# Three of four token groups of the output projection, residual, norm and transposition moved from the start of self-attention into the last tiles of cross-attention

**Trace summary.** The page is one execution under the profiler, slowest core; times in us unless marked ns, Lnnn a source line. Parts: engine busy times, 40 slices in busy tenths (PEclk is TensorE's granted clock), DMA queues, the critical chain, the costliest instruction groups (busy, mean ns, idle before and its releaser), DMA issues. The chain is left out here.

```text
span 1202.3 us, 41464 instructions
## 1 busy us (share of the span) xinstructions
PE 1073.3 (89%) x18314; PEld 717.8 (60%) x18314; DVE 805.1 (67%) x1435; ACT 642.3 (53%) x774; POOL 526.0 (44%) x630
## 2 busy tenths in 40 slices
PE   4479899999999999999999999987666699999996
PEld 2146566666666666666666666655545567777775
DVE  7887677887778787878787888783469751111115
ACT  5136566666666666666666666656352133333331
POOL 8796354655465546554655465610383310000001
PEclk8689899999999999999999999999887789999999
DMA  6976866665566567655765666440100000000001
GB/s 249 291 221 183 232 211 200 199 186 182 183 189 206 177 193 204 192 175 178 203 208 169 196 204 195 142 111 3 38 1 1 1 1 18 19 18 17 19 16 35
DMA packets 62866, 164.25 MB, mean 137 GB/s; under 512 B 7904, under 2 KB 18784, under 8 KB 62560
## 3 DMA queue, kind: packets, MB, share of 16 engines
q1 hardware_dynamic: 62688, 161.64, 43.8%
HBM read 117.88 MB, written 43.54 MB: 134 GB/s over the span
## 5 line engine op out<-in xcount | busy, mean ns | idle before, releaser
L620 ACT ACTIVATE probs<-score 128x1024 f32<-128x1024 f32 (+1 forms) x416 | 426.0, 1024 | 245.0 <-PE score L822 241.6
L654 DVE TENSOR_REDUCE mx<-maxps 128x2 f32<-128x802 f32 (+1 forms) x512 | 485.9, 986 | 78.6 <-PE maxps L804 76.9
L839 PE MATMUL pvps<-probs,v 128*17 128x128 f32 x6656 | 226.6, 274 | 0.4 <-issue 0.4
L521 POOL CAST kparts<-kf 128x400 bf16<-128x400 f32 (+1 forms) x128 | 68.0, 531 | 307.1 <-ACT kf L584 302.5
L822 PEld LDWEIGHTS score<-qc,kst 64*128 64x128 bf16 x6656 | 122.1, 96 | 126.5 <-ACT probs L620 83.6
L822 PE MATMUL score<-qc,kst 64*128 64x64 bf16 x6656 | 171.3, 192 | 25.2 <-ACT probs L620 19.7
L804 PE MATMUL maxps<-kst,qc 64*64 64x401 bf16 (+1 forms) x2048 | 170.2, 354 | 13.5 <-DVE mx L654 13.4
L839 PEld LDWEIGHTS pvps<-probs,v 128*17 128x17 f32 x6656 | 162.9, 97 | 12.3 <-issue 1.2
L1462 DVE SCALAR_TENSOR_TENSOR acc<-ps_dn,swe,acc 128x128 f32<-128x128 f32 x128 | 36.0, 344 | 171.9 <-PE ps_dn L1500 154.3
L1396 ACT ACTIVATE hT<-ps_up 128x512 f32<-128x512 f32 x128 | 76.0, 598 | 139.2 <-PE ps_up L1511 139.0
L789 PE MATMUL misc<-wv,ctxT 128*128 128x128 f32 (+1 forms) x832 | 126.8, 291 | 3.2 <-DVE v L684 1.8
(11 more groups left out here) (171 smaller groups left out, 769.8 us busy)
## 6 DMA issues: line engine op xcount, KB each, us to landing
kst<-k_scr SPq DMA_DIRECT2D x192, 400.2 KB, 5.2
k_scr<-kparts SPq DMA_DIRECT2D x32, 1200.8 KB, 5.1
ctxT<-in_ctxT SPq DMA_DIRECT2D x32, 800.5 KB, 6.1
kst<-in_mask SPq DMA_DIRECT2D x1, 3202.0 KB, 13.1
q_scr<-qc SPq DMA_DIRECT2D x6, 384.0 KB, 7.0
qc<-q_scr SPq DMA_DIRECT2D x6, 384.0 KB, 8.3
wup<-in_w_up SPq DMA_DIRECT2D x8, 256.0 KB, 2.8
wdn<-in_w_dn SPq DMA_DIRECT2D x8, 256.0 KB, 3.1
```

The costliest lines, as they stand in the source:

```text
L620: nc.scalar.activation(probs[tile % NPR][0:n, :], score[0:n, :, :].rearrange("k a c -> k (a c)"), ACT.Exp).then_inc(exp_done, 1)
L654: nc.vector.tensor_reduce(mx2[:, chunk, 2 * quad:2 * quad + 2], maxps[s % 2][:, :, 0:MCH[chunk][1]], AX.X, ALU.max).then_inc(max_red, 1)
L839: last = nc.tensor.matmul(pvps[32 * g:32 * g + VW, r * P:(r + 1) * P], v[p][0:n, t, pair, :], moving[:, pair, :, :], start=(t == 0 and r = ...
```

**Starting point.**

| what | value |
|---|---|
| time, median of 3 runs | 1206.57 us (1204.02 to 1207.99) |
| the profiled execution: its own time | 1204.14 us |
| the profiled execution: its span | 1202.3 us |
| PE busy / DVE busy / ACT busy / POOL busy, share of the span | 89% / 67% / 53% / 44% |
| mean granted TensorE clock | 0.958 |
| last write to `att` in cross-attention | at 852.37 us of the span |
| first instruction of self-attention on TensorE | at 855.99 us |

**Computes.**

```python
x = x + xattn(layernorm(x), ctx, ctx, mask)          # softmax attention, ends in o @ Wo.T + bo
h = layernorm(x)                                     # input of self-attention
q  = silu(h + h @ Wq.T + bq) + 0.5                   # then divided by its norm per head
ks = silu(h + h @ Wk[k].T + bk[k]) + 0.5             # k = 0, 1, the same
vs = h + h @ Wv[k].T + bv[k]
state = prod_k(ks[k].T @ vs[k])                      # per batch and head
x = x + (layernorm(q @ state) * g + b) @ Wo.T + bo
x = x + layernorm(moe(layernorm(x)))                 # 8 experts, top 2
```

**Patch.** For groups 0 to 2, transposition of `att`, projection by `x_wo`, residual, statistics, normalisation and transposition to `xnT` are done at positions 399 to 411 of cross-attention, in the PSUM banks of the row maxima and in the context buffers that are no longer used. `xnT` now lies in the memory of `kparts`. Self-attention begins with group 3 alone, and the fused projection of the first tiles is issued ahead of group 3's output projection. The general path (`Else`) does the same work after its last batch. In the diff, calls and counts that only follow from this are left out.

```diff
+NE = 3
+EARLY_PE = {399: (("att", 0), ("att", 1)), 401: (("wo", 0),), 403: (("att", 2),), 404: (("wo", 1),), 406: (("wo", 2),),
+            408: (("xn", 0), ("xn", 1)), 410: (("xn", 2),)}
+EARLY_ACT = {400: (("att", 0),), 401: (("att", 1),), 404: (("att", 2),), 409: (("xn", 0),), 410: (("xn", 1),),
+             411: (("xn", 2),)}
+EARLY_DVE = {401: (("sum", 0),), 403: (("norm", 0),), 404: (("sum", 1),), 406: (("norm", 1),), 407: (("sum", 2),),
+             409: (("norm", 2),)}
...
-        kparts = sb("kparts", [P, 3, SKP], BF16)
+        kparts = keep["kparts"]
...
+        e_att_bank = (maxps[0][:, 0, :], maxps[1][:, 1, :], maxps[0][:, 0, :])
+        e_wo_bank = maxps[0][:, 1, :]
+        e_xn_bank = (maxps[1][:, 0, :], maxps[1][:, 1, :], maxps[1][:, 0, :])
+        e_part = lambda a, g: a[:, 512 * g:512 * g + 512]
+        e_tiles = lambda g: range(4 * g, 4 * g + 4)
...
+            for g in range(NE):
+                pool.wait_ge(e_var, 4 * g + 4)
+                mine = slice(4 * g, 4 * g + 4)
+                nc.gpsimd.tensor_tensor(query.rstd[:, mine], query.mv[:, mine, 1], query.eps_t[:, mine], ALU.add)\
+                    .then_inc(e_eps, 1)
+                pool.wait_ge(e_eps, g + 1)
+                nc.gpsimd.tensor_tensor(query.rstd[:, mine], query.rstd[:, mine], query.expo[:, mine], ALU.pow)\
+                    .then_inc(e_rstd, 1)
...
+            def early(kind, g):
+
+                if kind == "att":
+                    if g == 0:
+                        act.wait_ge(late_in, LATE)
+                        act.wait_ge(v_done, NB * 4)
+                    act.wait_ge(e_attT_ps, g + 1)
+                    nc.scalar.activation(e_part(ctxT[0], g), e_att_bank[g], ACT.Identity, bias=w["x_bv"][:, 0:1])\
+                        .then_inc(e_attT, 1)
+                else:
+                    if g == 0:
+                        act.wait_ge(k_scr_in, NB * 16)
+                    act.wait_ge(e_xnT_ps, g + 1)
+                    nc.scalar.activation(e_part(xnT, g), e_xn_bank[g], ACT.Copy).then_inc(e_xnT, 1)
 
...
+                    for kind, g in EARLY_ACT.get(pos, ()):
+                        early(kind, g)
...
+            def early(kind, g):
+
+                if kind == "sum":
+                    if g == 0:
+                        dve.wait_ge(xb_done, 1)
+                        dve.wait_ge(v_done, NB * 4)
+                    dve.wait_ge(e_wo_ps, g + 1)
+                    nc.vector.tensor_tensor(x_sb[:, 4 * g:4 * g + 4, :], e_wo_bank.rearrange("p (t d) -> p t d", d=D),
+                                            x_sb[:, 4 * g:4 * g + 4, :], ALU.add).then_inc(e_sum, 1)
+                    dve.wait_ge(e_sum, g + 1)
+                    for t in e_tiles(g):
+                        nc.vector.bn_stats(query.stats[:, t, :], x_sb[:, t, :]).then_inc(e_stat, 1)
+                    dve.wait_ge(e_stat, 4 * g + 4)
+                    for t in e_tiles(g):
+                        nc.vector.bn_aggr(query.mv[:, t, :], query.stats[:, t, :]).then_inc(e_var, 1)
+                else:
+                    dve.wait_ge(e_rstd, g + 1)
+                    for t in e_tiles(g):
+                        last = nc.vector.tensor_scalar(ctxT[1][:, t * P:(t + 1) * P], x_sb[:, t, :],
+                                                       query.mv[:, t, 0:1], query.rstd[:, t:t + 1],
+                                                       ALU.subtract, ALU.mult)
+                    last.then_inc(e_xn, 1)
...
+            def early(kind, g):
+
+                if kind == "att":
+                    if g == 0:
+                        pe.wait_ge(max_red, NB * 16)
+                        pe.wait_ge(late_in, LATE)
+                    elif g == 2:
+                        pe.wait_ge(e_attT, 1)
+                    pe.wait_ge(att_done, 16 * g + 16)
+                    for t in e_tiles(g):
+                        last = nc.tensor.transpose(e_att_bank[g][:, (t % 4) * P:(t % 4 + 1) * P],
+                                                   att[:, t * P:(t + 1) * P], ident[:, :])
+                    last.then_inc(e_attT_ps, 1)
+                elif kind == "wo":
+                    pe.wait_ge(e_attT, g + 1)
+                    if g:
+                        pe.wait_ge(e_sum, g)
+                    for t in e_tiles(g):
+                        last = nc.tensor.matmul(e_wo_bank[:, (t % 4) * P:(t % 4 + 1) * P],
+                                                ctxT[0][:, t * P:(t + 1) * P], w["x_wo"][:, :], start=True, stop=True)
+                    last.then_inc(e_wo_ps, 1)
+                else:
+                    pe.wait_ge(e_xn, g + 1)
+                    if g == 1:
+                        pe.wait_ge(e_attT, 2)
+                    elif g == 2:
+                        pe.wait_ge(e_xnT, 1)
+                    for t in e_tiles(g):
+                        last = nc.tensor.transpose(e_xn_bank[g][:, (t % 4) * P:(t % 4 + 1) * P],
+                                                   ctxT[1][:, t * P:(t + 1) * P], ident[:, :])
+                    last.then_inc(e_xnT_ps, 1)
 
             pe.wait_ge(w_in, 48)
...
-                for g in range(NG):
-                    n = rnd * NG + g
+                for g in range(NG) if rnd else (NG - 1,):
+                    n = nth(rnd, g)
...
-            for g in range(NG):
-                out_of_psT(g, part(attT, g), bias=w["x_bv"][:, 0:1])
-            for g in range(2):
-                out_of_psT(NG + g, part(xnT, g))
...
+            dve.wait_ge(m_done, 1)
+            nc.vector.tensor_tensor(x_sb[:, grp(NG - 1), :], psM[1][:, :].rearrange("p (t d) -> p t d", d=D),
+                                    x_sb[:, grp(NG - 1), :], ALU.add).then_inc(m_evac, 1)
+            dve.wait_ge(m_evac, 1)
+            statistics(0, NG - 1, lambda t: x_sb[:, t, :])
...
+                    normalise(0, NG - 1, lambda t: x_sb[:, t, :], xn1)
...
-            for g in range(NG):
-                into_psT(g, lambda t: att[:, cols(t)], g)
-                if g:
-                    into_psM(0, attT, w["x_wo"][:, :], g - 1, g)
-            into_psM(0, attT, w["x_wo"][:, :], NG - 1, NG)
-            def project(g):
-                for t in tiles(g):
-                    pe.wait_ge(t_evac, NG + g + 1)
-                    if t >= 2:
-                        pe.wait_ge(y_done, t - 1)
-                    nc.tensor.matmul(q_of(t)[:, 0:QK], xnT[:, cols(t)], wsum[:, 0:QK], start=True, stop=True)
-                    if t >= 2:
-                        pe.wait_ge(v_copied, t - 1)
-                    nc.tensor.matmul(v_of(t)[:, 0:VV], xnT[:, cols(t)], wsum[:, QK:QK + VV], start=True, stop=True)\
-                        .then_inc(p_done, 1)
-
+            def project(t):
+                if t >= 2:
+                    pe.wait_ge(y_done, t - 1)
+                nc.tensor.matmul(q_of(t)[:, 0:QK], xnT[:, cols(t)], wsum[:, 0:QK], start=True, stop=True)
+                if t >= 2:
+                    pe.wait_ge(v_copied, t - 1)
+                nc.tensor.matmul(v_of(t)[:, 0:VV], xnT[:, cols(t)], wsum[:, QK:QK + VV], start=True, stop=True)\
+                    .then_inc(p_done, 1)
+
+            into_psT(0, lambda t: att[:, cols(t)], NG - 1)
             pe.wait_ge(wsum_done, 1)
-            for g in range(NG):
-                pe.wait_ge(n_done, g + 1)
-                into_psT(NG + g, lambda t: xn1[:, t, :], g)
-                if g:
-                    project(g - 1)
-            project(NG - 1)
+            for t in range(2):
+                project(t)
+            pe.wait_ge(t_evac, 1)
+            for t in tiles(NG - 1):
+                last = nc.tensor.matmul(psM[1][:, cols(t % GT)], attT[:, cols(t)], w["x_wo"][:, :], start=True, stop=True)
+            last.then_inc(m_done, 1)
+            for t in range(2, 2 * GT):
+                project(t)
+            pe.wait_ge(n_done, 1)
+            into_psT(1, lambda t: xn1[:, t, :], NG - 1)
+            for t in range(2 * GT, NT):
+                if t == 3 * GT:
+                    pe.wait_ge(t_evac, 2)
+                project(t)
             for g in range(NG):
                 pe.wait_ge(k_ready, g + 1)
-                into_psT(2 * NG + g, lambda t: y[:, t, 0:D], g)
...
+            "kparts": kparts, "xnT": kparts[:, :, :].rearrange("p s n -> p (s n)")[:, 0:2 * TOK].bitcast(F32),
```

More of the change, by code:

```diff
@@ L288, in cross_attention @@
     q_scr, k_scr, ident, ident_b, att = (keep[n] for n in ("q_scr", "k_scr", "ident", "ident_b", "att"))
+    x_sb, xnT = keep["x_sb"], keep["xnT"]
     with ExitStack() as ctx:
@@ L354, in cross_attention @@
             sem("pick_fill"), sem("pick_done"), sem("fill_done"), sem("fill_evac"), sem("arg_fill"), sem("arg_done"))
+        e_attT_ps, e_attT, e_wo_ps, e_sum, e_stat, e_var, e_eps, e_rstd, e_xn, e_xnT_ps, e_xnT = (
+            sem(n) for n in ("e_attT_ps", "e_attT", "e_wo_ps", "e_sum", "e_stat", "e_var", "e_eps", "e_rstd", "e_xn",
+                             "e_xnT_ps", "e_xnT"))
```

(89 more changed lines are left out.)

**Estimate beforehand.** An exponential-and-scores loop of 1.53 us paces the cross-attention tail, then a serial chain precedes the first qkv matmul. Saving 7.5 us minus 1.8 us added gives 5.7 us net: 1200.9 us, range 1197.5 to 1205.0.

**Outcome.** Change in run time: -0.68%.

The change makes the kernel faster by about 7.6 us: 1199.15 us (median of 17 runs, 1192.22 to 1203.77) against 1206.77 us (17 runs beside them, 1203.44 to 1214.69), a ratio of 0.9932 with a 95% interval of 0.9915 to 0.995. A second comparison of the same two kernels gave 0.9928 (0.9909 to 0.9948).

A forecast was written before the change was run, and what follows sets the result against it.

The forecast's parts named there:

- the sum: Whole kernel: 7.5 us saved at the biased tiles minus 1.8 us added in the cross-attention tail, net 5.7 us.
- The main cause: Start of self-attention: the change takes away three quarters of the serial chain before the first qkv matmul.
- The saving: Fused projection in self-attention: the last biased tile, at 896.64 us before, should come 7 to 8 us earlier.
- One step: Start of self-attention: TensorE can start the qkv matmuls once `wsum` is ready, at about 859 us instead of 869.38.
- The cost in the tail: Last tiles of cross-attention: six ScalarE evacuations, some 1.3 us in all, plus half a microsecond of waiting; 1.8 us.
- a late wait: Tail of cross-attention: waiting late for the normalised groups may add half a microsecond.
- The matmuls: Tail of cross-attention: added matmuls fall mostly on positions without a value product, where TensorE has 1.1 us idle.
- just keeps up: Self-attention: GpSimd starts on `vv` near 867 instead of 872.28, only 5.3 us earlier, and barely holds the pace.
- The slower side: Qkv matmuls stay slow and inserted groups hold up the exponentials by some 3 us: 1210 us, chance of slower 0.05.
- The case that was feared: Fused projection: qkv matmuls stay at 1.48 us for two, against 0.81, eating the 8 us over 14 tiles.

The follow-up runs named there:

- the transpositions alone: Kernel before the change with 36 transpositions of `att` added on TensorE in the tail, into banks nobody reads: 1205.24 us, ratio 0.9995.

**Why the prediction was right.**

The forecast was 1200.9 us and faster; measured were 1199.15 us, and a gain of 7.6 us where the sum had 5.7 us. Both terms of the sum were on the cautious side, the saving too small and the cost too large.

**The main cause, as forecast.** The three groups formed a serial chain ahead of the first projection of q, k and v, in which the engines wait for each other: from the start of self-attention to the first biased tile 17.86 us. In the last tiles of cross-attention the same chain runs beside a loop of exponential and scores, and costs that loop next to nothing (0.6 us). After the change the first biased tile comes 8.47 us after the start (7.94 us in a second trace), 9.4 and 9.9 us earlier. The proof is the kernel with the same work done after the last tile instead of between the tiles: 1214.77 us, 16.9 us slower than with the overlap and slower than before the change (done bare, in this order, a group takes 4.4 us, where the kernel before took 2.9 us). With only the memory moved the kernel took 1208.02 us, ratio 1.0007 (0.9983 to 1.0032), so no share of the new place of `xnT` is seen, and one of over 2 us is excluded.

**The saving, forecast as 7 to 8 us at the last biased tile.** Measured from the start of self-attention it was 7.7 us in one trace and 9.8 us in the other, against the first trace of before; against a second one (41.40 us) 8.4 and 10.5 us. The size was right at the lower end and up to 3 us short at the upper. One step was off: the first qkv matmul was expected 3 us after the start of self-attention, with `wsum` as late as before, and it came at 1.18 us because VectorE began `wsum` at once. The first biased tile was forecast 9.65 us after the start and came at 8.47 and 7.94 us. This part was not foreseen: with the early work left out altogether, but self-attention as changed, VectorE came late again and the first biased tile at 10.60 us, so about 2 us of the saving hang on VectorE's prompt start, whose cause is open.

**The cost in the tail, forecast as 1.8 us: this term was mis-sized.** The prediction put six evacuations of 0.60 to 0.69 us (the rows that it names show 0.69 us; the 0.60 us stand at 866.31 us of the trace of the kernel before) into gaps of 0.50 us, charged 0.1 to 0.25 us for each and set down 1.3 us for all, plus half a microsecond for a late wait. Measured was zero for the evacuations as such: exponentials with an evacuation between them start 1.53 us apart, as without. The step that failed was to compare an operation's listed duration with the idle time in brackets. The evacuation is listed from 828.53 us, 0.1 us before the exponential's listed end (827.61 + 1.02), and the next exponential starts at 829.14 us, 0.61 us after the evacuation's start, although that is listed at 0.68 us. The other half microsecond was right: 0.14 us where a projection waited for its evacuation and 0.46 us where group 2's transposition waited for VectorE. The whole tail came out 0.59 us longer. The matmuls fell, as forecast, on positions without a value product. With this early work alone added to the kernel before, its results thrown away, the tail was 0.6 us longer in both traces, and the time was 1204.71 us (ratio 0.9965, 0.9944 to 0.9985) and, measured again, 1206.10 us (ratio 1.0000, 0.9986 to 1.0015).

**GpSimd "just keeps up".** It started its additions 10.09 us after the start of self-attention instead of 16.33 us, 6.2 us earlier where 5.3 us were forecast, and its rate was no limit: cut to 16 columns, its additions left the time at 1198.51 us against 1197.91 and 1199.15 us. But they are not free, and the forecast charged nothing for them: beside them VectorE's normalisation of group 3 took 3.00 us instead of 1.11 us, and the 14th of 16 biased tiles came 30.41 us after the start instead of 28.13 us with the short ones.

**The slower side.** It was to come from qkv matmuls that stay at the lower clock. They did at first: the matmul of tile 0 for q and k (two records in the profile, shown as x2) took 1.65 us and that of tile 2, at 867.23 us, again 1.65 us, with 0.50 of the clock granted from 868 to 870 us. From 870.98 us on it took 0.81 to 0.91 us. In the second trace the clock was at 1.00 from 864 us on, the matmul of tile 2 took 0.91 us and the last biased tile came 2.1 us earlier. So here the clock decides about 2 us between single executions. The case that was feared, the slow pace over all 14 later tiles, would by the forecast's own rows (1.48 and 0.81 us) be 9.4 us and did not come.

**What to carry to other kernels.**

A serial chain across several engines is worth moving into a stretch where one short loop between two engines sets the pace and the others idle. What matters is on which positions each piece lands: the pieces without a partner to wait for were free, and the two that waited (for an evacuation, for a normalisation) cost 0.14 and 0.46 us. Whether an operation fits into a gap is better read from the start times of the operations around it than from its listed duration against the idle time. Before a single trace is compared with another, cut both at common events: equal kernels here had spans of 1202.3 and 1210.8 us.

**What the runs showed of the hardware.**

**The lower clock can fall into a stretch where TensorE waits much.** In the second trace of the unchanged kernel the tail took 30.99 us instead of 28.97 us. Timeline, TensorE and ScalarE in the tail, and below it the windows of the same trace (columns: us, busy time and instructions of PE, PEld, DVE, ACT, POOL, granted clock as a share of 2.4 GHz, DMA share, GB/s):

```profile
837.89 0.41 PE L822 MATMUL score<-qc,kst 64*128 64x64 bf16 x16 [0.56 <-ACT probs L620]
...
839.89 1.91 PE L839 MATMUL pvps<-probs,v 128*17 128x128 f32 x32
...
841.73 0.61 PE L822 MATMUL score<-qc,kst 64*128 64x64 bf16 x16
842.38 1.02 ACT L620 ACTIVATE probs<-score 128x1024 f32<-128x1024 f32 x1 [1.35 <-PE score L822]
...
847.56 0.41 PE L822 MATMUL score<-qc,kst 64*128 64x64 bf16 x16 [1.12 <-ACT probs L620]
```

```profile
830.00:835.00 5.00, 2.52 (x97) 1.91 (x96) 0.00 (x0) 3.54 (x4) 0.00 (x0) 1.00 0.02 3
...
840.00:845.00 5.00, 3.88 (x84) 2.80 (x86) 0.00 (x0) 2.94 (x3) 0.00 (x0) 0.50 0.01 3
```

At 0.50, the 1.2 GHz level, the value products of two tiles took 1.91 us instead of 1.07 us and the scores 0.61 us instead of 0.41 us; both are then in the way of the next exponential, which waits 1.35 us instead of 0.50 us. Before the fall TensorE was busy for 2.52 of 5 us. The same windows of the changed kernel, the first of them while the early work runs, with TensorE busy throughout and the clock up in both:

```profile
830.00:835.00 5.00, 5.00 (x114) 3.87 (x113) 3.85 (x17) 3.71 (x5) 1.23 (x2) 1.00 0.01 2
...
840.00:845.00 5.00, 3.79 (x102) 2.89 (x95) 2.67 (x13) 4.05 (x5) 1.21 (x2) 1.00 0.02 3
```

Of five profiled tails without added work three had such a stretch (29.98, 30.99 and 31.78 us against 28.96 and 28.97 us); of six with work added on TensorE none had (28.96 to 29.57 us). The Trainium skill, page "TensorE: Matmul & The Clock Gate", section "What's actually happening", says that "the default state is throttled, and activity releases the throttle"; the traces agree in part: three of the five emptier tails were at the lower level for a time, two at the same activity were not. What this is worth in the median stays open: with the transpositions alone the ratio was 0.9995 (0.9975 to 1.0015), so a gain of more than 3 us is excluded and one of 1 us is not.

**GpSimd's additions stretch VectorE's normalisation.** The four operations on group 3 took 3.00 us beside GpSimd's full additions and 1.11 us beside the short ones. The Trainium skill, page "SBUF — State Buffer", section "Who interferes with whom", names the port pair that VectorE and GpSimd share as the one place where engines contend in SBUF, by an exclusive lock; the two durations agree with that. At the 14th of the 16 biased tiles the kernel with short additions was 2.28 us ahead; at the last one only 0.81 us (32.19 us after the start against 33.00 us), because TensorE's clock had fallen to 0.50 from 889 to 892 us there. The medians, 1198.51 us with the short additions and 1199.15 and 1197.91 us with the full ones, do not show a gain.

**VectorE's late start.** At the start of self-attention VectorE's first instruction came 1.85 to 2.29 us after GpSimd's in the five traces of kernels without early work on VectorE, and within 0.03 us in the six with it. The idle time ends with VectorE's sequencer in the profile. The cause was not tried; it is worth 2.27 us at the first projection, and 2.1 us at the last biased tile, between the changed kernel and the one with the early work left out.
